# Moving the value products and the side steps to other chunk positions in a cross-attention and expert kernel

## Chip, cores and metric

The kernel runs on one core of a Trainium2 chip. The metric is the device time of one execution in microseconds. The engines are TensorE (PE; its weight loads are listed as PEld), VectorE (DVE), ScalarE (ACT), GpSimd (POOL) and SyncE (SP, which issues most DMAs). They run side by side and meet only at semaphores.

## What is computed

```python
# x (32, 100, 128), ctx (32, 1444, 128); 16 heads of 8; 8 experts, top 2
q = (layernorm(x) @ W_q.T)   # per batch 100 queries
k, v = ctx @ W_k.T, ctx @ W_v.T   # per batch 1444 keys and values
e = exp(clip(q k^T / sqrt(8), -50, 50)); attn = e / sum(e)
x = x + ((attn @ v) @ W_o.T)
z = layernorm(x)
p, idx = top_k(softmax(z @ gate_w), 2); w = p / sum(p)
x = x + sum_j w_j * (gelu(z @ w1[idx_j]) @ w2[idx_j])
```

All is in float32.

## The kernel before

The 32 batches run one after the other. The scores of a batch are 48 units (12 tiles of 128 keys times 4 groups of 4 heads), each one matmul with 400 columns into a PSUM bank. The units are cut into 20 chunks of 3 or 2 (`UNITS`). TensorE writes a chunk (`score_chunk`, L735), ACT takes its exponential from PSUM into the ring `probs` of 24 units (L949), and DVE clips it in place (L1094). TensorE then multiplies the clipped probabilities with the values: `weigh_values(p, h)` (L747) does half a tile, h from 0 to 23, as four 17-column matmuls that stand side by side in the array, accumulating in `o_sum`. A tile has two halves, and needs the clip of the chunk that holds its last unit.

The loop `attend` of TensorE goes over c, 0 to 19, the position. At c it issues in this order: the scores of chunk c + 1 (the scores have two sets of PSUM banks, so they wait for ACT's exponential of chunk c - 1), then the steps planned for c, then the halves h with `HALF_AT[h] == c`. A value of `HALF_AT` from 20 on means position value - 20 of the next batch.

The steps are what a batch needs beside scores and halves: `turn` k (transposing four tiles of the next batch's context, ACT copies them into `ctxT`, L909), `key` k (the key projection, L661, copied by ACT, split in two parts by DVE, and stacked by 4 DMAs on SP for each part of it), `value` k (the value projection, L672, copied by DVE, L1032), `query` (L666), all three kinds for the next batch; and for the batch before: `heads` (four transposes of the sums, L708), `queries` (transpose, L711), `project` (output projection and residual, L713; DVE and POOL then do the layer norm), `tokens` (transpose, L717), `gate` (L721) and `rank` (L728, L729), after which POOL sends the token rows to the experts' lists. `STEPS` gives their order, `STEP_AT` their positions. Each writes one of the two banks of `scratch`, in turn, and waits until the step two earlier has been emptied.

All engines build their own program from the same two tables with the function `planned`: ACT at position c does the exponential of chunk c and then its copies for the steps at c; DVE at c clips chunk c - 1 and then does its part of the steps at c. `take_sums` copies the finished `o_sum` of the batch before at the position behind the last half, and `norm_tokens`, `pick` and `second_share` stand one or two positions behind `project` and `gate` (`PROJECTED`, `GATED`). ACT overwrites a slot of the ring only when the halves that read it are done (`pv_done`).

In batch 0 the steps of the batch before are replaced with transposes of the normalized tokens (`norm`, L680). In the last batch only the steps of the batch before remain, and after it the rest of the halves and the last chain of steps follow. Then the routing table is built and 57 tiles of 128 rows go through the experts.

Of the kernel before, what the change touches and what calls it, by code (L numbers as in the profile page):

```python
# [48 lines left out]
def xattn_moe(nc, x, ctx, mask, W_q, W_k, W_v, W_o, gate_w, w1, w2, out):  # L49
# [17 lines left out]
    RING_UNITS = FIRST_UNIT[RING]  # L67
    SB0, SB1 = 3, 2
    HALVES = 2 * TILES
    HALF_AT = [6] * 6 + [11] * 5 + [14] * 4 + [18] * 5 + [21] * 4  # L70
    KC = 4
    KSTEPS = TILES // KC

# [30 lines left out]
    for k in range(KSTEPS):  # L104
# [3 lines left out]

    FINISH = [("heads", 0), ("queries", 0), ("project", 0), ("tokens", 0), ("gate", 0), ("rank", 0)]

    STEPS = [("turn", 0), ("turn", 1), ("heads", 0), ("value", 0), ("queries", 0), ("key", 0), ("project", 0),
             ("value", 1), ("key", 1), ("query", 0), ("turn", 2), ("tokens", 0), ("gate", 0), ("value", 2),
             ("key", 2), ("rank", 0)]
    STEP_AT = [0, 0, 3, 4, 5, 6, 8, 8, 10, 10, 13, 13, 15, 16, 17, 19]
    IN_LAST = [s in FINISH for s in STEPS]

    ALONE = PREPARE[7:9] + [("first query", n) for n in range(2)] + PREPARE[9:]

    FIRST_STEPS = [s if s in PREPARE else ("norm", QSTEPS - len(FINISH) + FINISH.index(s)) for s in STEPS]
    assert len(STEPS) == len(STEP_AT) and len(STEPS) % 2 == 0 and QSTEPS - len(FINISH) == 2  # L120
    PROJECTED, GATED = [STEP_AT[STEPS.index((name, 0))] for name in ("project", "gate")]

    def scratch_step(b, n):

        return len(STEPS) * b + len(ALONE) + n

    def scratch_use(b, n):

        use = len(ALONE) + n
        return use % 2, len(STEPS) // 2 * b + use // 2  # L130

    def planned(b, c):

        first = isinstance(b, int) and b == 0
        last = isinstance(b, int) and b == B - 1
        steps = [n for n in range(len(STEPS)) if STEP_AT[n] == c and (not last or IN_LAST[n])]
        return [((FIRST_STEPS if first else STEPS)[n], sum(IN_LAST[:n]) if last else n) for n in steps]
# [11 lines left out]
    def chunk_of(unit):  # L149

        return max(c for c in range(CHUNKS) if FIRST_UNIT[c] <= unit)
# [5 lines left out]
    def later(b, least=1):  # L157

        return not isinstance(b, int) or b >= least
# [7 lines left out]
    with es:  # L167
# [484 lines left out]
        def _(pe):  # L652
# [88 lines left out]
            def weigh_values(p, h):  # L741


                t, s = divmod(h, 2)
                for g in range(GROUPS):
                    u = (t * GROUPS + g) % RING_UNITS
                    last = nc.tensor.matmul(o_sum[32 * g:32 * g + VW, s * PQ:(s + 1) * PQ],  # L747
                                            v_ones[p][:, t, 2 * g + s, :],
                                            probs[:, u, s * PQ:(s + 1) * PQ],
                                            start=(t == 0 and s == 0), stop=(t == TILES - 1),  # L750
                                            skip_group_check=True)
                last.then_inc(pv_done, 1)
# [33 lines left out]
            def attend(i, p, b, last_one):  # L786
                for c in range(CHUNKS):
# [19 lines left out]
                    for h in range(HALVES):  # L807
                        if HALF_AT[h] == c:
                            pe.wait_ge(probs_ready, CHUNKS * b + chunk_of(h // 2 * GROUPS + GROUPS - 1) + 1)
# [5 lines left out]
                            weigh_values(p, h)  # L815
                        elif HALF_AT[h] == c + CHUNKS and later(b):
                            pe.wait_ge(probs_ready, CHUNKS * (b - 1) + chunk_of(h // 2 * GROUPS + GROUPS - 1) + 1)
# [9 lines left out]
            for h in range(HALVES):  # L827
                if HALF_AT[h] >= CHUNKS:
                    pe.wait_ge(probs_ready, CHUNKS * (B - 1) + chunk_of(h // 2 * GROUPS + GROUPS - 1) + 1)
# [168 lines left out]
        def _(dve):  # L998
# [97 lines left out]
            def take_sums(b):  # L1096

                dve.wait_ge(pv_done, HALVES * (b + 1))
                nc.vector.tensor_copy(o_raw[:], o_sum[:, 0:GQ]).then_inc(o_taken, 1)
# [103 lines left out]
            def attend(p, b):  # L1203
                for c in range(CHUNKS):
                    if c == HALF_AT[-1] + 1 - CHUNKS and later(b):
                        take_sums(b - 1)
# [142 lines left out]
```

## Time and profile before

| | us |
|---|---|
| median of 3 runs | 1089.36 |
| lowest and highest | 1088.67, 1090.64 |
| the profiled execution | 1090.64 |
| its span | 1088.7 |

The profile shows one execution. Its span is what lies between the first and the last instruction; the execution's own time has 1.9 us around it. In the rows the halves, keys, values and small projections show two records for a matmul, the scores and transposes one. Records of matmuls overlap, so a duration is best read from the start of one piece to the start of the next. Times stand in us from the start of the span.

### The profile page before, as it was taken

How to read it: one execution, taken by the hardware profiler on the slowest of the kernel's cores; microseconds unless marked ns; L12 is line 12 of the kernel's file. 1: busy time of each engine (PE TensorE's matmuls, PEld its weight loads, DVE VectorE, ACT ScalarE, POOL GpSimd, SP SyncE). 2: the span in 40 equal slices, each digit the busy share in tenths (PEclk: the TensorE clock that was granted, in tenths of full speed). 3: DMA queues.
4: the chain of work that ended last, by engine and by line, in shares of the span. 5: the costliest groups of instructions: out<-in, count | busy, mean ns of one | idle time of the engine just before them, and what ended most of it. 6: DMA issues, size and time to landing. Idle time of an engine off the chain costs nothing.

```text
span 1088.7 us, 32326 instructions
## 1 busy us (share of the span) xinstructions
PE 1007.0 (92%) x10544; PEld 767.3 (70%) x10545; DVE 765.7 (70%) x2084; ACT 755.7 (69%) x1088; POOL 222.7 (20%) x324
## 2 busy tenths in 40 slices
PE   3599999999999999999999999999999998499980
PEld 2477777777777777777777777777777775399980
DVE  3567777777777777777777777777777776344433
ACT  1477787777777777787777777777777786144430
POOL 2711111111111111111111111111111111155554
PEclk8699999999999999999999999999999999599995
DMA  6535555555555555555555555555555546122216
GB/s 172 160 128 179 176 180 177 175 177 177 177 175 178 175 177 175 177 175 176 176 176 176 176 175 173 174 174 174 173 173 174 173 150 189 28 70 64 66 43 181
DMA packets 144308, 172.71 MB, mean 159 GB/s; under 512 B 32224, under 2 KB 88548, under 8 KB 144276
## 3 DMA queue, kind: packets, MB, share of 16 engines
q1 hardware_dynamic: 139380, 165.67, 46.4%
q0 software_dynamic: 4896, 6.63, 2.1%
q8 instruction: 18, 0.29, 0.1%
q14 instruction: 14, 0.11, 0.0%
HBM read 36.83 MB, written 22.08 MB: 54 GB/s over the span
## 4 chain that ended last, share of the span: by engine, by line
PE 89%; DMA 3%; SPq 3%; POOL 2%; issue 1%; DVE 1%; ACT 1%; POOLq 0%; DVEq 0%; ACTq 0%
PE scores L735 31%; PE o_sum L747 26%; PE scratch L672 7%; PE scratch L661 7%; PE scores L854 5%; PE scores L865 5%; PE scratch L656 4%; DMA x_all<-in_x_dram 1%; PE scratch L708 1%; SPq L528 1%; POOL w_sb L590 1%; ACT probs L949 1%; PE scratch L717 1%; SPq L447 1%; PE scratch L713 1%
## 5 line engine op out<-in xcount | busy, mean ns | idle before, releaser
L949 ACT ACTIVATE probs<-scores 128x800 f32<-128x800 f32 (+1 forms) x640 | 596.7, 977 | 144.5 <-PE scores L735 143.7
L1094 DVE TENSOR_SCALAR probs<-probs 128x800 f32<-128x800 f32 (+1 forms) x640 | 401.3, 660 | 57.9 <-ACT probs L949 54.4
L735 PE MATMUL scores<-q_stack,k_stack 128*128 128x400 f32 x1536 | 423.3, 385 | 16.8 <-DVE mask_f L1081 11.3
L735 PEld LDWEIGHTS scores<-q_stack,k_stack 128*128 128x128 f32 x1536 | 250.0, 190 | 99.1 <-issue 49.5
L747 PE MATMUL o_sum<-probs,v_both 128*17 128x200 f32 x6144 | 291.3, 334 | 0.6 <-DVE probs L1094 0.6
L747 PEld LDWEIGHTS o_sum<-probs,v_both 128*17 128x17 f32 x6144 | 164.7, 97 | 120.4 <-DVE probs L1094 36.3
L615 POOL DMA_INDIRECT expert_rows<-rows,row_atu x64 | 75.0, 1172 | 483.0 <-DVE row_atu L1191 443.2
L672 PE MATMUL scratch<-w_turned,ctxT 128*128 128x128 f32 x768 | 102.2, 277 | 0.0
L672 PEld LDWEIGHTS scratch<-w_turned,ctxT 128*128 128x128 f32 x768 | 98.3, 193 | 0.3 <-ACT q_full L917 0.2
L661 PE MATMUL scratch<-ctxT,w_turned 128*128 128x512 f32 x186 | 90.7, 569 | 0.0
L913 ACT COPY k_full<-scratch 128x512 f32<-128x512 f32 (+1 forms) x93 | 52.1, 561 | 26.2 <-PE scratch L661 24.0
L1032 DVE COPY v_both<-scratch 128x512 f32<-128x512 f32 x93 | 64.2, 691 | 7.9 <-PE scratch L672 5.3
L639 POOL DMA_INDIRECT expert_outputs<-ctx_nat,tile_home x57 | 56.0, 983 | 64.3 <-DVE ctx_nat L1299 63.3
L1009 DVE TENSOR_TENSOR k_lo<-k_full,k_hi 128x512 fp32r<-128x512 f32 (+1 forms) x93 | 61.4, 660 | 3.2
L854 PE MATMUL scores<-ctxT 128*128 128x128 f32 x456 | 62.3, 281 | 0.0
L865 PE MATMUL scores<-w_sb,k_full 128*128 x456 | 61.3, 278 | 0.2 <-issue 0.2
L979 ACT ACTIVATE k_full<-scores 128x512 f32<-128x512 f32 x57 | 34.0, 597 | 38.7 <-PE scores L854 38.1
L854 PEld LDWEIGHTS scores<-ctxT 128*128 128x128 f32 x456 | 57.1, 197 | 0.4 <-issue 0.2
L1007 DVE CAST k_hi<-k_full 128x512 fp32r<-128x512 f32 (+1 forms) x93 | 38.2, 411 | 26.7 <-ACT k_full L913 26.7
L865 PEld LDWEIGHTS scores<-w_sb,k_full 128*128 128x128 f32 x456 | 56.1, 194 | 0.7 <-issue 0.5
L909 ACT COPY ctxT<-scratch 128x512 f32<-128x512 f32 (+1 forms) x93 | 49.2, 564 | 5.3 <-PE scratch L656 1.3
L605 POOL TENSOR_SCALAR rstd<-moments 100x1 f32<-100x1 f32 x32 | 7.7, 241 | 212.8 <-DVE moments L1134 212.8
(145 smaller groups left out, 751.1 us busy)
## 6 DMA issues: line engine op xcount, KB each, us to landing
k_stack<-k_hi SPq DMA_DIRECT2D x192, 256.0 KB, 2.9
k_stack<-k_lo SPq DMA_DIRECT2D x192, 256.0 KB, 3.0
expert_rows<-fill SPq DMA_DIRECT2D x32, 406.2 KB
xT_and_ctx<-in_ctx_dram SPq DMA_DIRECT2D x16, 704.0 KB
ctx_nat<-in_ctx_dram SPq DMA_DIRECT2D x16, 704.0 KB
q_rep<-q_parts SPq DMA_DIRECT2D x128, 50.0 KB
q_stack<-q_rep SPq DMA_DIRECT2D x128, 50.0 KB, 1.9
v_both<-expert_rows SPq DMA_DIRECT2D x57, 65.0 KB, 1.8
```

The lines of the kernel that those rows point to most:

```text
L615: nc.gpsimd.indirect_dma_start(out=expert_rows[0:E * CAP, :], out_offset=bass.IndirectOffsetOnAxis(ap=row_atu[:, k:k + 1], axis=0), in_=ro ...
L639: nc.gpsimd.indirect_dma_start(out=outputs[:, :], out_offset=bass.IndirectOffsetOnAxis(ap=tile_home[n][:], axis=0), in_=tile_out[n], in_of ...
L661: return nc.tensor.matmul(into[:, 0:KEYS[k]], w_turned[:, WK, :], ctxT[:, KEY_COLS[k]], start=True, stop=True)
L672: last = nc.tensor.matmul(scratch[:, j * P:(j + 1) * P], ctxT[:, t * P:(t + 1) * P], w_turned[:, WV, :], start=True, stop=True)
L735: last = nc.tensor.matmul(score_banks(c)[:, m, :], k_stack[p][:, g, t * P:(t + 1) * P], q_stack[p][:, :, g, :], start=True, stop=True)
L747: last = nc.tensor.matmul(o_sum[32 * g:32 * g + VW, s * PQ:(s + 1) * PQ], v_ones[p][:, t, 2 * g + s, :], probs[:, u, s * PQ:(s + 1) * PQ], ...
L854: last = nc.tensor.matmul(hidden_in[n % 2][:, c * P:(c + 1) * P], w1_tile[:, n % 2, c * P:(c + 1) * P], tileT[:, n % 2, :], start=True, st ...
L865: last = nc.tensor.matmul(y_in[n % 2], hiddenT[:, n % 2, c, :], w2_sb[:, bass.ds(expert, 1), c, :].rearrange("f o d -> f (o d)"), start=(c ...
L949: nc.scalar.activation(probs_of(c), score_banks(c), ACT.Exp, scale=SCALE).then_inc(exp_ready, 1)
L1009: nc.vector.tensor_tensor(k_lo[:, cols], k_full[:, k, 0:KEYS[k]], k_hi[:, cols].bitcast(F32), ALU.subtract).then_inc(k_split, 1)
L1032: nc.vector.tensor_copy(v_ones[p][:, k * KC:(k + 1) * KC, :, 0:2 * DH], scratch[:, bank, :].rearrange("p (t n d) -> p t n d", t=KC, n=PAIR ...
L1094: nc.vector.tensor_scalar(chunk, chunk, LOW, HIGH, ALU.max, ALU.min).then_inc(probs_ready, 1)
```

## The change

Two tables of positions are replaced. The number of halves and steps does not change, nor does their arithmetic. The halves, which stood at 5 positions (6, 11, 14, 18, 21), stand at 9 (5, 6, 8, 10, 12, 15, 18, 20, 22). Both keys 0 and 1 come before `heads`, all three values after `project`, the turns of tiles 0 and 1 no longer share a position, and `take_sums` moves from position 2 to 3, as it follows from `HALF_AT`.

```diff
-    HALF_AT = [6] * 6 + [11] * 5 + [14] * 4 + [18] * 5 + [21] * 4
+    HALF_AT = [5, 5, 6, 6, 8, 8] + [10] * 6 + [12, 15, 15, 15, 18, 18, 20, 20] + [22] * 4
...
-    STEPS = [("turn", 0), ("turn", 1), ("heads", 0), ("value", 0), ("queries", 0), ("key", 0), ("project", 0),
-             ("value", 1), ("key", 1), ("query", 0), ("turn", 2), ("tokens", 0), ("gate", 0), ("value", 2),
-             ("key", 2), ("rank", 0)]
-    STEP_AT = [0, 0, 3, 4, 5, 6, 8, 8, 10, 10, 13, 13, 15, 16, 17, 19]
+    STEPS = [("turn", 0), ("turn", 1), ("key", 0), ("key", 1), ("heads", 0), ("query", 0), ("queries", 0),
+             ("turn", 2), ("project", 0), ("key", 2), ("value", 0), ("tokens", 0), ("gate", 0), ("value", 1),
+             ("value", 2), ("rank", 0)]
+    STEP_AT = [0, 1, 2, 4, 4, 5, 8, 8, 9, 10, 12, 12, 13, 14, 17, 19]
```

## Rows read from the trace of the kernel before

**Rows 1.** The page, busy time, share of the span and instructions of each engine.
```profile
PE 1007.0 (92%) x10544; PEld 767.3 (70%) x10545; DVE 765.7 (70%) x2084; ACT 755.7 (69%) x1088; POOL 222.7 (20%) x324
```

**Rows 2.** Busy time in stretches of one batch: length, TensorE busy, clock, DMA.
```profile
494.43:521.89 27.46, 27.46 (x303) 1.00 0.53 177
...
878.86:905.00 26.14, 25.19 (x285) 1.00 0.55 189
```

**Rows 3.** Chain of waits, six-half groups of batches 1 and 31 (start, length).
```profile
82.65 2.16 PE o_sum L747 x48
...
905.00 2.15 PE o_sum L747 x48
```

**Rows 4.** TensorE's timeline from 500 to 526 us: start, us, operation, records.
```profile
500.52 0.81 PE L735 MATMUL scores<-q_stack,k_stack 128*128 128x400 f32 x3
501.26 1.89 PE L747 MATMUL o_sum<-probs,v_both 128*17 128x200 f32 x40
503.08 1.19 PE L735 MATMUL scores<-q_stack,k_stack 128*128 128x400 f32 x5
504.11 0.67 PE L656 MATMUL scratch<-ident,ctx_nat 128*128 128x128 f32 x4
...
505.34 1.55 PE L747 MATMUL o_sum<-probs,v_both 128*17 128x200 f32 x32
506.81 0.82 PE L735 MATMUL scores<-q_stack,k_stack 128*128 128x400 f32 x3
507.47 0.26 PE L721 MATMUL scratch<-gate_sb,zT 128*100 128x8 f32 x2
...
508.04 1.05 PE L672 MATMUL scratch<-w_turned,ctxT 128*128 128x128 f32 x8
508.97 0.64 PE L735 MATMUL scores<-q_stack,k_stack 128*128 128x400 f32 x2
...
516.82 1.40 PE L735 MATMUL scores<-q_stack,k_stack 128*128 128x400 f32 x5
518.05 0.60 PE L708 MATMUL scratch<-ident,o_raw 128*100 128x128 f32 x4
518.46 0.63 PE L735 MATMUL scores<-q_stack,k_stack 128*128 128x400 f32 x2
...
520.85 1.04 PE L661 MATMUL scratch<-ctxT,w_turned 128*128 128x512 f32 x2
521.83 2.23 PE L747 MATMUL o_sum<-probs,v_both 128*17 128x200 f32 x48
523.98 1.00 PE L735 MATMUL scores<-q_stack,k_stack 128*128 128x400 f32 x4
...
525.04 1.06 PE L672 MATMUL scratch<-w_turned,ctxT 128*128 128x128 f32 x8
525.85 1.16 PE L735 MATMUL scores<-q_stack,k_stack 128*128 128x400 f32 x5
```

**Rows 5.** Waits from 200 to 900 us: total us, times, longest.
```profile
PEld o_sum L747 <- DVE probs L1094: 29.0, 63, 0.8
PEld scores L735 <- ACT probs L949: 27.9, 99, 0.9
```

**Rows 6.** DVE's timeline, clips of chunks 1 and 2 of that batch.
```profile
517.45 1.41 DVE L1094 TENSOR_SCALAR probs<-probs 128x800 f32<-128x800 f32 x2
```

**Rows 7.** ACT's timeline, exponentials of chunks 10, 16, 1 and 2, 3, and 6.
```profile
499.30 1.17 ACT L949 ACTIVATE probs<-scores 128x1200 f32<-128x1200 f32 x1 [0.54 <-PE scores L735]
...
507.75 1.17 ACT L949 ACTIVATE probs<-scores 128x1200 f32<-128x1200 f32 x1 [0.47 <-PE scores L735]
...
515.42 1.92 ACT L949 ACTIVATE probs<-scores 128x800 f32<-128x800 f32 x2
...
517.57 0.84 ACT L949 ACTIVATE probs<-scores 128x800 f32<-128x800 f32 x1 [0.23 <-issue]
...
520.81 1.17 ACT L949 ACTIVATE probs<-scores 128x1200 f32<-128x1200 f32 x1
```

## Prediction

> **What bounds the kernel now.** I read the busy shares first. TensorE is busy 92% of the span, DVE 70% and ACT 69% [rows 1]. A busy TensorE can still be a waiting one, so the question is whether its stream has gaps. The comparison of stretches shows that one batch takes 27.46 us and that TensorE's records cover all of it at the full granted clock [rows 2]. The chain of waits confirms the period: the six-half group of `o_sum` matmuls starts at 82.65 us in batch 1 and at 905.00 us in batch 31, 30 batches later (822.35 us; the last of them is shorter, 26.14 us [rows 2, 3]). So the attention loop is paced by TensorE, and whatever changes in its period counts about 30 times. Everything behind the loop (gate chain, experts, the final sums) is untouched.
>
> TensorE's own timeline then says what the 27.46 us consist of [rows 4]. I use c for the chunk position (the loop over `CHUNKS`), "half" for one call of `weigh_values` (four 17-column products side by side, 8 records), and "group" for halves that stand behind one another.
>
> **Price of a group of halves.** Groups of 6, 5 and 4 halves last 2.15, 1.82 and 1.47 us from their start to the next score matmul (521.83 to 523.98, 501.26 to 503.08, 505.34 to 506.81). The slope is 0.34 us a half; what is left is 0.11 to 0.12 us a group. Around it two more pieces are lost. In front: three scores that run into a group take 0.74 us (500.52 to 501.26), three that run into the gate step take 0.66 us (506.81 to 507.47), so 0.08 us. Behind: five scores after a group take 1.03 us (503.08 to 504.11) and three take 0.66 us, so one score is 0.185 us and a stretch of scores after a group has a start of about 0.105 us, a weight load with nothing over it. Together 0.115 + 0.08 + 0.105 = 0.30, I take 0.31 us a group [rows 4].
>
> Is that a wait, or the price of switching? The wait list blames DVE's clip and ACT's exponentials for the weight loads around the groups [rows 5], so it has to be checked. Before the group at 521.83 the clips of chunks 1 and 2, all that its first four halves need, had ended at 518.86 [rows 6]. The scores at 523.98 need chunk 6's exponential, which ended at 520.81 + 1.17 = 521.98, two us earlier [rows 7]. Yet the leftover is the same 0.11 to 0.12 us in all three groups. It is a price of the switch. The Trainium skill (TensorEngine Tiling (Array Packing), section Tiling Modes, Key Properties) says that changing the tiling mode drains TensorE; by that rule each of a group's two switches costs, whoever is ready, and the trace agrees with its 0.31 us at groups whose operands had waited for microseconds. If the rule did not hold here and the loss were the named waits, more groups would cost nothing, which is the rival below that ends faster.
>
> **The change part by part.** No instruction is added or taken away: 48 scores, 24 halves and the 16 steps of a batch stay, and so do the DMAs. Only their positions move, and with them every wait.
>
> 1. *Number of groups.* Before, the halves stand at five positions (6, 11, 14, 18, and 21, which is position 1 of the next batch). After, at nine: 5, 6, 8, 10, 12, 15, 18, 20 and 22. Scores stand between any two of them. Four more groups: 4 x 0.31 = +1.24 us a batch. Six of the nine now follow a step instead of scores (before: one, behind key 0). Steps with 128 columns leave for scores at no loss (value, 525.04 to 525.85, 0.81 us, plus the 0.1 us start of the scores, is what its eight matmuls take), so the switch is paid behind them too. If it were not, the entry of 0.08 us would fall away: low bound 0.23 us a group, 0.92 us; high bound 0.34, 1.36 us.
>
> 2. *Steps.* Positions that interrupt the scores by a step or a group number 16 before and 16 after. No cost.
>
> 3. *Waits for exponentials that vanish.* Chunk c+2's scores wait for chunk c's exponential. Where the wait is real, the load starts 0.05 us after ACT ends. Before this happens four times a batch. (a) Chunk 4: five scores take 1.24 us (516.82 to 518.05) instead of 1.03, exponential over at 517.34 [rows 4, 7]: 0.20 us. (b) Chunk 5, behind `heads`: load at 518.46, exponential of chunk 3 over at 518.41: 0 to 0.1, I take 0.08. (c) Chunk 12: load at 500.52, exponential over at 500.47: 0 to 0.2, I take 0.15. (d) Chunk 18: the value step at 508.04 takes 0.93 us instead of 0.81, exponential over at 508.92: 0.12. Sum 0.55 us, bounds 0.32 to 0.62. (a) and (b) come from two copies of `ctxT` right behind one another on ACT (both turns at position 0), (c) from key 1 and query at the same position. The new order spreads them over positions 0, 1, 2, 4 and 5, and puts halves at 15, ahead of chunk 17. I count all four as gone.
>
> 4. *Waits that appear.* For each chunk c the work between its last score and chunk c+2's scores must cover 0.28 us (507.47 to the exponential at 507.75), the exponential (1.17 us for 3 units, 0.84 for 2), 0.05 and a bare load of 0.10: 1.60 or 1.27 us [rows 4, 7]. That work is the steps and halves at c-1 and c and the scores of c+1. In the new order the smallest are: chunk 14, gate 0.20 + two scores 0.37 + value 0.91 = 1.48 against 1.60, a stall of 0.12; chunk 4, 0.37 + key 1 0.90 (key 0's 0.98 up to 521.83 less a switch of 0.08) + heads 0.41 = 1.68 against 1.60; chunk 7, two halves 0.99 + 0.37 = 1.36 against 1.27; chunk 16, three halves 1.33 + 0.37 = 1.70 against 1.60; chunk 17, 0.37 + 0.91 = 1.28 against 1.27. The same reckoning gives 0.12 us for (d) above, which is what was measured. So 0.12, and 0.03 for the four that stand within 0.1 us: +0.15 us, bounds 0.1 to 0.6.
>
> 5. *Waits of halves for clips.* Before, each half stands at least two positions behind the last chunk its tile needs. After, the halves of tile 5 stand at 10 and need chunk 9, and the first of tile 6 at 12 needs chunk 11: one position. At 10 there are still the scores of chunk 11, key 2 and four halves (0.37 + 0.74 + 1.36 us; key 2 has 420 columns, key 0 512) between the exponential and the need, at 12 two scores, a value step and the tokens step (1.4 us), against a clip of about 0.6 us. Covered, cost 0; if DVE is late by a value copy (0.7 us) it is still covered at 10 and about even at 12. Queued behind the clip on DVE are the split of key 2 and the value copy, needed by nobody for positions.
>
> 6. *Ring, scratch, chains.* ACT overwrites a probability slot only after its halves: every half is still issued four or more positions ahead of that. The scratch users of one bank stay at least one position apart, `heads` to `queries` has four positions, `tokens` to `gate` one, `gate` to `rank` six. `norm_tokens` stays two positions behind `project`. Keys are stacked earlier on SP, with more room than now. All hidden; uncovered, one of them would cost some 0.2 us a batch.
>
> Sum for a batch: +1.24 - 0.55 + 0.15 = +0.84 us, 30 batches: +25.2. Batch 0 gets three more groups, 0.93 us, and has its own waits: about +1.2. The last batch waits for ACT and has less TensorE work, so about +0.3. Total +26.7 on the profiled execution's 1090.6: 1117.3. That execution is 1.3 above the median of the three runs shown, so 1116.0.
>
> **Rivals.**
> A, the above: switches cost more than the waits give back. 1116, own range 1105 to 1125.
> B, slower still: the new order also meets new waits, at the four boundaries within 0.1 us and at position 12 for the clip. DVE's copies of value 0 and key 2 stand close to clips there. With 0.65 instead of 0.15 us of new waits a batch, 15 us more: 1131. Against it: ACT is busy only 69% and DVE 70%.
> C, the other side, faster: the 0.31 us a group is no price of the switch but hides in waits that occur anyway (the wait list names DVE and ACT for it [rows 5]). Then only the stalls count: -0.55 + 0.15 = -0.40 us, 30 times -12: 1077. It decides if a group costs under 0.10 us (0.40 / 4). Against it stand three equal leftovers with operands ready 2 to 3 us before.
> D, no measurable change: groups behind a step are nearly free and all stalls vanish; that needs about 0.10 to 0.15 us a group. 1090.
>
> **How the numbers follow.** A 0.76, B 0.14, C 0.07, D 0.03. The prediction is A's 1116. Low: 4 x 0.23 - 0.62 + 0 = +0.30 us a batch gives 1099; high end of the bounds 1.36 - 0.32 + 0.6 gives 1139. I take 1100 to 1130, which leaves C, D and the outer part of B outside. The least that a measurement of this kernel can tell from no change is about 0.2%. Faster 0.08, same 0.03, slower 0.89.
>
> **What would show it.** After: a batch of 28.1 to 28.5 us; nine groups of halves in it, a group of two lasting 0.79 to 0.80 us from start to start (2 x 0.34 + 0.115), a single one 0.45; no load 0.05 us behind an exponential for chunks 4, 5, 12, 18, one for chunk 16. Wrong if: two-half groups last 0.70 us or less (C); if loads of `v_both` at position 10 or 12 start right behind a clip, or chunks 6, 9, 18, 19 behind an exponential (B); or if the two-position reckoning misses because ACT's backlog, which it ignores, is larger in the new order.

## Result and profile after

The changed kernel takes 1108.3 us (median of 4 runs, 1107.36 to 1109.66) against 1089.36. The ratio, taken over more executions than these (19 of the changed kernel), is 1.0168, 95% interval 1.0155 to 1.018; the two medians alone give 1.0174. It is slower, by 19 us where 27 were forecast (1116, range 1100 to 1130); 1108.3 also lies inside A's own range of 1105 to 1125.

The page's line of busy shares, which answers to [rows 1], and the comparison of two batches after (length, TensorE busy, clock, DMA), which answers to [rows 2]:

```profile
PE 1029.4 (93%) x10544; PEld 756.1 (68%) x10545; DVE 759.5 (69%) x2084; ACT 769.2 (69%) x1088; POOL 245.8 (22%) x324
```

```profile
483.56:511.75 28.19, 28.19 (x303) 1.00 0.51 171
511.75:539.92 28.17, 28.17 (x302) 1.00 0.51 171
```

DVE and ACT are about as busy as before (DVE 70% and then 69%, ACT 69% in both), and TensorE's share even rose a little (1007.0 of 1088.7 us is 92.5%, 1029.4 of 1107.9 us is 92.9%), while the kernel became slower. A batch takes 28.2 us instead of 27.46, and in both profiles TensorE's records cover all of it. From the first score of one batch to that of the next the median is 28.20 us after and 27.46 before: +0.74 us, where the forecast had +0.84.

TensorE's timeline of one such batch (start, us, operation, records), to be read beside [rows 4]:

```profile
504.75 0.46 PE L666 MATMUL scratch<-xT_and_ctx,w_turned 128*128 x2
505.14 0.87 PE L747 MATMUL o_sum<-probs,v_both 128*17 128x200 f32 x16
505.94 0.63 PE L735 MATMUL scores<-q_stack,k_stack 128*128 128x400 f32 x2
506.50 0.87 PE L747 MATMUL o_sum<-probs,v_both 128*17 128x200 f32 x16
507.31 1.00 PE L735 MATMUL scores<-q_stack,k_stack 128*128 128x400 f32 x4
...
508.24 0.67 PE L656 MATMUL scratch<-ident,ctx_nat 128*128 128x128 f32 x4
508.84 0.87 PE L747 MATMUL o_sum<-probs,v_both 128*17 128x200 f32 x16
509.64 0.82 PE L735 MATMUL scores<-q_stack,k_stack 128*128 128x400 f32 x3
...
511.68 2.23 PE L747 MATMUL o_sum<-probs,v_both 128*17 128x200 f32 x48
513.83 1.18 PE L735 MATMUL scores<-q_stack,k_stack 128*128 128x400 f32 x5
...
515.74 0.25 PE L717 MATMUL scratch<-ident,rows 100*128 100x100 f32 x1
515.92 0.53 PE L747 MATMUL o_sum<-probs,v_both 128*17 128x200 f32 x8
516.38 0.82 PE L735 MATMUL scores<-q_stack,k_stack 128*128 128x400 f32 x3
517.04 0.26 PE L721 MATMUL scratch<-gate_sb,zT 128*100 128x8 f32 x2
517.15 0.61 PE L735 MATMUL scores<-q_stack,k_stack 128*128 128x400 f32 x2
517.60 1.05 PE L672 MATMUL scratch<-w_turned,ctxT 128*128 128x128 f32 x8
518.54 0.81 PE L735 MATMUL scores<-q_stack,k_stack 128*128 128x400 f32 x3
519.28 1.21 PE L747 MATMUL o_sum<-probs,v_both 128*17 128x200 f32 x24
```

The groups of halves are what was forecast. Two halves (16 records) last 0.80 us to the next score matmul (505.14 to 505.94) and again 0.81 (506.50 to 507.31), one half 0.46 (515.92 to 516.38), six 2.15 (511.68 to 513.83): 0.34 us a half and 0.12 a group. Where scores run into a group, they take the 0.08 us more: three take 0.74 us (518.54 to 519.28) against 0.66 into the gate step (516.38 to 517.04).

The one wait that was forecast to appear is there too. ACT's timeline after, in the same batch:

```profile
504.01 0.59 ACT L913 COPY k_full<-scratch 128x512 f32<-128x512 f32 x1
...
517.31 1.90 ACT L949 ACTIVATE probs<-scores 128x1200 f32<-128x1200 f32 x2 [0.29 <-PE scores L735]
```

The two exponentials of chunks 14 and 15 begin at 517.31; the first takes 1.17 us as those in [rows 7], so it ends at 518.48, and the scores of chunk 16 load 0.05 us later, at 518.53 to 518.54. The value step ahead of them takes 0.94 us (517.60 to 518.54) instead of 0.81: 0.13 us, forecast 0.12. Three of the four old waits are gone and the fourth is down to a trace: the loads of chunks 4, 5, 12 and 18 stood 0.05 us behind their exponentials before, and stand 0.94, 0.21, 2.08 and 0.06 us behind them now (medians over 28 batches). Chunk 18 was one of the four reckoned to stand within 0.1 us; in some batches its load still follows at 0.05 us, but hardly late. The trace of the kernel before has two more loads close behind their exponential that the prediction did not count, those of chunk 15 (0.05 us) and chunk 2 (0.06). At chunk 15 nothing is lost: `tokens` ahead of it takes 0.08 us, as it does in halves_only, where that load stands 0.58 us behind. What chunk 2 loses, if anything, is not known. After, the two stand 0.10 and 0.62 us behind.

The rest of the time: from the first score to batch 31's, the loop is 21.4 us longer; batch 31 itself to its last half is 1.1 us shorter, and the part behind it 0.9 us shorter, in one profiled execution of each. That last number means little: in the profiles of the ten kernels of this study, all with the same code there, this part takes 161.7 to 163.8 us from the end of the last half.

### The profile page after: what moved, and what is told of

Same layout as the page of the kernel before. It is cut to its first block, busy times and chain, and to the rows that moved or that the text cites. A ratio compares the mean times of both kernels' runs of the same rounds, so it can differ in the third digit from the quotient of the medians.

```text
span 1107.9 us, 32396 instructions
## 1 busy us (share of the span) xinstructions
PE 1029.4 (93%) x10544; PEld 756.1 (68%) x10545; DVE 759.5 (69%) x2084; ACT 769.2 (69%) x1088; POOL 245.8 (22%) x324
## 4 chain that ended last, share of the span: by engine, by line
PE 90%; DMA 3%; SPq 2%; DVE 1%; issue 1%; ACT 1%; POOL 0%; POOLq 0%; DVEq 0%; ACTq 0%
PE scores L735 31%; PE o_sum L747 26%; PE scratch L672 7%; PE scratch L661 7%; PE scores L854 5%; PE scores L865 5%; PE scratch L656 4%; DMA x_all<-in_x_dram 1%; PE scratch L708 1%; SPq L528 1%; PE scratch L666 1%; SPq L447 1%; PE scratch L713 1%; ACT probs L949 1%; PE scratch L729 1%
## 5 line engine op out<-in xcount | busy, mean ns | idle before, releaser
L949 ACT ACTIVATE probs<-scores 128x800 f32<-128x800 f32 (+1 forms) x640 | 615.0, 974 | 166.4 <-PE scores L735 163.5
L735 PE MATMUL scores<-q_stack,k_stack 128*128 128x400 f32 x1536 | 414.3, 379 | 14.2 <-DVE mask_f L1081 11.3
L1094 DVE TENSOR_SCALAR probs<-probs 128x800 f32<-128x800 f32 (+1 forms) x640 | 396.2, 654 | 19.3 <-ACT probs L949 14.8
L735 PEld LDWEIGHTS scores<-q_stack,k_stack 128*128 128x128 f32 x1536 | 247.5, 189 | 115.0 <-issue 103.8
L747 PE MATMUL o_sum<-probs,v_both 128*17 128x200 f32 x6144 | 316.0, 335 | 0.1
L747 PEld LDWEIGHTS o_sum<-probs,v_both 128*17 128x17 f32 x6144 | 151.0, 97 | 132.4 <-issue 72.5
L909 ACT COPY ctxT<-scratch 128x512 f32<-128x512 f32 (+1 forms) x93 | 52.1, 560 | 20.3 <-PE scratch L656 20.1
L605 POOL TENSOR_SCALAR rstd<-moments 100x1 f32<-100x1 f32 x32 | 17.0, 532 | 209.4 <-DVE moments L1134 209.4
```

Of the source, the lines that this page charges most:

```text
L735: last = nc.tensor.matmul(score_banks(c)[:, m, :], k_stack[p][:, g, t * P:(t + 1) * P], q_stack[p][:, :, g, :], start=True, stop=True)
L949: nc.scalar.activation(probs_of(c), score_banks(c), ACT.Exp, scale=SCALE).then_inc(exp_ready, 1)
L1094: nc.vector.tensor_scalar(chunk, chunk, LOW, HIGH, ALU.max, ALU.min).then_inc(probs_ready, 1)
```

## Experiments

S is the theory of the prediction: a fixed price for each group plus waits that follow from how much work stands between a chunk's scores and those two chunks later. W says the price of a group is a wait in disguise, N that only the number of groups counts. All edits are to the two tables only.

**One group more, nothing else.**

```diff
-    HALF_AT = [6] * 6 + [11] * 5 + [14] * 4 + [18] * 5 + [21] * 4
+    HALF_AT = [6] * 4 + [7] * 2 + [11] * 5 + [14] * 4 + [18] * 5 + [21] * 4
```

> The kernel before with one group of six halves cut in two, four at position 6 and two at 7, with two score matmuls between; steps untouched. Theory S (a group of halves has a fixed price of 0.31 to 0.32 us, whoever is ready): 32 batches with one more group, about +10 us, 1099 us, period 27.46 + 0.32 = 27.78 us. Rival W (the loss around a group is a wait for DVE's clip or ACT's exponential that occurs anyway): no change, 1089 us, period 27.46.

Measured: 1098.29 us, ratio 1.0092 (1.0075 to 1.0109); the median period 27.78 us, +0.316. TensorE's timeline of this kernel at positions 6 and 7:

```profile
526.92 1.55 PE L747 MATMUL o_sum<-probs,v_both 128*17 128x200 f32 x32
528.40 0.63 PE L735 MATMUL scores<-q_stack,k_stack 128*128 128x400 f32 x2
528.96 0.87 PE L747 MATMUL o_sum<-probs,v_both 128*17 128x200 f32 x16
529.76 0.65 PE L735 MATMUL scores<-q_stack,k_stack 128*128 128x400 f32 x2
```

Six halves in one group took 2.15 us up to the next scores and were ready to go on (521.83 to 523.98 in [rows 4]). Here four take 1.48 and two take 0.80, which is 2.28, and the two scores between last 0.56 us (528.40 to 528.96) for 0.37 us of work. 0.13 + 0.19 = 0.32 us. No matmul was added and no operand came later. S holds at this place, W would have had 0. The edit also cuts a run of four scores in two, so the 0.32 us is the price of a group with scores on both sides of it; what a group costs behind a step is not measured here.

**The new halves with the old steps.** `HALF_AT` of the changed kernel, `STEPS` and `STEP_AT` of the kernel before.

> The new positions of the halves with the old steps. Theory S with the two-position reckoning (between a chunk's scores and those two chunks later there must be 1.60 or 1.27 us of other work): positions 4, 7, 14 lose their halves or steps and chunk 16's scores wait 1 to 2 us for ACT, with further waits at chunks 0, 9 and 14: period 30 to 32 us, 1170 to 1230 us. Rival N (only the number of groups matters, waits are small change): 27.46 + 1.29 = 28.7 us a batch, 1129 us.

Measured: 1210.32 us, ratio 1.1115 (1.1096 to 1.1134), period 31.14 us (the median; every fourth or fifth batch takes 32.7). TensorE's timeline at positions 13 to 15, and ACT's:

```profile
505.71 0.82 PE L735 MATMUL scores<-q_stack,k_stack 128*128 128x400 f32 x3 [0.29 <-ACT probs L949]
506.37 0.67 PE L656 MATMUL scratch<-ident,ctx_nat 128*128 128x128 f32 x4
506.97 0.30 PE L717 MATMUL scratch<-ident,rows 100*128 100x100 f32 x1
507.06 0.61 PE L735 MATMUL scores<-q_stack,k_stack 128*128 128x400 f32 x2
508.86 1.28 PE L735 MATMUL scores<-q_stack,k_stack 128*128 128x400 f32 x3 [1.19 <-ACT probs L949]
```

```profile
507.08 0.51 ACT L909 COPY ctxT<-scratch 128x420 f32<-128x420 f32 x1 [0.69 <-PE scratch L656]
507.49 0.25 ACT L924 COPY zT<-scratch 128x100 f32<-128x100 f32 x1
507.62 1.19 ACT L949 ACTIVATE probs<-scores 128x1200 f32<-128x1200 f32 x1
```

At 505.71 stand the scores of chunk 14, then turn 2 and tokens, then two scores of chunk 15, and then nothing: position 14 has lost its halves. Chunk 16's scores need chunk 14's exponential, and ACT begins that at 507.62, behind its two copies for the steps at position 13. It ends at 508.81, the load is at 508.86, and TensorE has stood still for 1.2 us. The loads of chunks 0, 3, 9 and 14 stand 0.05 us behind their exponentials too; chunk 3 was not among those expected.

**The new steps with the old halves.** The other way round: `STEPS` and `STEP_AT` of the changed kernel, `HALF_AT` of the kernel before.

> The new steps with the old positions of the halves, five groups. Theory S with the two-position reckoning: position 3 is empty and position 5 has only the query, so chunk 5 waits about 1.2 us, chunk 18 with 16 and 17 empty about 1.2, chunks 7, 11, gate about 0.5 to 0.8 each: period 30 to 32 us, 1170 to 1230 us. Rival N (the new steps take the four old waits away, and the group count is the old one): 27.46 - 0.4 = 27.06 us a batch, 1077 us.

Measured: 1214.19 us, ratio 1.1155 (1.1136 to 1.1173), period 31.56 us (the mean; batches alternate between 31.51 and 31.60). TensorE's timeline, two of its waits:

```profile
511.47 1.18 PE L735 MATMUL scores<-q_stack,k_stack 128*128 128x400 f32 x5
513.71 0.63 PE L735 MATMUL scores<-q_stack,k_stack 128*128 128x400 f32 x2 [1.06 <-ACT probs L949]
...
523.11 1.11 PE L735 MATMUL scores<-q_stack,k_stack 128*128 128x400 f32 x3
525.16 0.64 PE L735 MATMUL scores<-q_stack,k_stack 128*128 128x400 f32 x2 [0.94 <-ACT probs L949]
```

513.71 is chunk 18, behind two positions without steps and halves (15 and 16; the expectation named 16 and 17), 525.16 chunk 5, both with a wait of about 1 us, at the chunks that the reckoning named. Each table alone costs 11 to 12%, both together 1.7%. N had 1129 for the first and 1077 for the second; it is out. The two tables are one schedule: halves stand where steps leave a gap for ACT.

**Where the forecast was 0.10 us a batch too high.** In the changed kernel four records of turn 2 stand directly in front of two halves (508.24 to 508.84 above). The turn's last transpose has 36 rows, and before it stood in front of `tokens`.

```diff
-    STEPS = [..., ("queries", 0), ("turn", 2), ("project", 0), ...]
+    STEPS = [..., ("turn", 2), ("queries", 0), ("project", 0), ...]
```

> The changed kernel with turn 2 issued ahead of queries at position 8, so the 36-row transpose no longer stands directly in front of the halves. If the 0.10 us a batch by which the forecast was too high came from two switches falling together there (36-row transpose and halves), this costs 0.1 to 0.2 us a batch, +3 to +5 us on the changed kernel's 1108.3: 1111 to 1114 us. If not (the saving is elsewhere): unchanged within 1 us.

Measured: 1113.56 us (ratio to the kernel before 1.0238, 1.0221 to 1.0255), 5.3 us above the changed kernel; the period is 28.37 us, +0.17. Its timeline at position 8:

```profile
509.41 0.67 PE L656 MATMUL scratch<-ident,ctx_nat 128*128 128x128 f32 x4
510.01 0.30 PE L711 MATMUL scratch<-ident,attn 100*128 100x100 f32 x1
510.24 0.87 PE L747 MATMUL o_sum<-probs,v_both 128*17 128x200 f32 x16
```

The turn takes 0.60 us in both. `queries`, one transpose of 100 rows, took 0.09 us between scores and turn; between the 36-row transpose and the halves it takes 0.23. That is 0.14 of the 0.17 us, in this place: the halves directly behind turn 2 pay less for the switch. That the 36 rows are the reason is argued, not tested alone. What speaks for it in the changed kernel: a turn of four full tiles takes 0.36 us in front of scores (526.80 to 527.16) and 0.53 in front of halves (524.82 to 525.35), 0.17 more. Turn 2 has less to transpose, takes 0.60, and takes no more in front of halves than in front of `queries`; it looks as if it had a switch inside it already.

**The query's late start.** In the changed kernel `query` stands at position 5 and uses the scratch bank that key 1 used at position 4. ACT's copy of key 1 ends at 504.60 (504.01 + 0.59), and the query starts at 504.75 and takes 0.39 us.

```diff
-    STEP_AT = [0, 1, 2, 4, 4, 5, 8, 8, 9, 10, 12, 12, 13, 14, 17, 19]
+    STEP_AT = [0, 1, 2, 4, 4, 6, 8, 8, 9, 10, 12, 12, 13, 14, 17, 19]
```

> The changed kernel with the query step at position 6 instead of 5. In its trace the query starts about 0.1 us late, 0.14 us behind ACT's copy of key 1 out of the same scratch bank. If that is a wait for the bank, it goes: 28.20 - 0.09 = 28.11 us a batch, 1105.5 us. If it is something of the query step itself (its address in a register, its short matmuls): 1108.3 us, no change.

Measured: 1106.54 us (ratio to the kernel before 1.017, 1.0154 to 1.0186), period 28.13 us, 0.07 less than the changed kernel's. At position 6 the query takes 0.30 us up to the halves:

```profile
504.31 0.36 PE L666 MATMUL scratch<-xT_and_ctx,w_turned 128*128 x2
504.61 0.87 PE L747 MATMUL o_sum<-probs,v_both 128*17 128x200 f32 x16
```

So it was a wait for the bank. The period carries this verdict; the 1.8 us between the two medians is near what the runs scatter (all 19 of the changed kernel lie between 1105.94 and 1109.66, the four of this one between 1106.01 and 1107.29).

**Schedules from the reckoning.** If S is right, a schedule can be worked out that has few groups and no waits.

```diff
+    HALF_AT = [6] * 5 + [11] * 5 + [14] * 4 + [16] * 4 + [21] * 6
+    STEPS = [("turn", 0), ("turn", 1), ("heads", 0), ("value", 0), ("query", 0), ("key", 0), ("queries", 0),
+             ("project", 0), ("value", 1), ("turn", 2), ("key", 1), ("tokens", 0), ("key", 2), ("gate", 0),
+             ("value", 2), ("rank", 0)]
+    STEP_AT = [0, 0, 3, 3, 4, 5, 5, 7, 8, 10, 10, 13, 13, 15, 18, 19]
```

> New positions for both tables, chosen by the reckoning: five groups of halves (6, 11, 14, 16, 21), and steps placed so that every chunk has 1.60 or 1.27 us of other work between its scores and those two chunks later. Theory S (period = work without waits, 26.87 us, plus 0.32 us for each group beyond five, plus the waits): the four waits for ACT of the kernel before go, 0.55 us a batch, period 26.9 us, about 1072 us. Rival N (the number of groups alone sets the period, the waits of before cost nothing that can be had back): five groups, so 27.46 us and 1089 us as before.

Measured: 1077.73 us, ratio 0.9908 (0.9894 to 0.9921), period 27.18 us. Faster, by 0.28 us a batch where 0.55 were expected. The loads of chunks 0 and 15 still stand 0.05 us behind their exponentials. At chunk 15 this looks like a loss of 0.13 us, as key 2 takes 0.53 us up to the scores:

```profile
525.24 0.89 PE L661 MATMUL scratch<-ctxT,w_turned 128*128 128x420 f32 x2
525.77 0.73 PE L735 MATMUL scores<-q_stack,k_stack 128*128 128x400 f32 x2
526.43 1.55 PE L747 MATMUL o_sum<-probs,v_both 128*17 128x200 f32 x32
```

The next experiment, where this load stands 0.89 us behind its exponential, shows that it is none: there key 2 takes 0.40 us and the two scores 0.79 (504.54, 504.94, 505.73), together 1.19 us, as here (525.24 to 526.43). The value step ahead of chunk 0 takes its usual 0.81 us as well. The two turns at position 0 take 0.87 us instead of 0.79. The rest of the missing 0.27 us was not taken apart; a part of it is that the waits of the kernel before were worth less than 0.55 us (see step 3 below).

```diff
-    HALF_AT = [6] * 5 + [11] * 5 + [14] * 4 + [16] * 4 + [21] * 6
+    HALF_AT = [6] * 5 + [11] * 3 + [12] * 2 + [14] * 4 + [16] * 4 + [21] * 6
```

> fit_a with the group at 11 cut in two (three halves at 11, two at 12). fit_a should have almost no waits for ACT, so a price that was a wait in disguise would not show. Theory S: +0.32 us a batch on fit_a, +10 us. Rival W: no change against fit_a.

Measured: 1087.94 us, ratio to the kernel before 0.9994 (0.9985 to 1.0004), 10.2 us above fit_a; period 27.51 us, +0.33. The price of a group with scores on both sides is the same at another place, in another schedule. It alone takes back all that fit_a had gained.

```diff
+    HALF_AT = [6] * 5 + [10] * 5 + [13] * 3 + [16] * 4 + [18] * 2 + [21] * 5
+    STEPS = [("turn", 0), ("turn", 1), ("heads", 0), ("value", 0), ("key", 0), ("turn", 2), ("queries", 0),
+             ("value", 1), ("project", 0), ("key", 1), ("key", 2), ("query", 0), ("tokens", 0), ("value", 2),
+             ("gate", 0), ("rank", 0)]
+    STEP_AT = [0, 0, 3, 3, 5, 6, 8, 8, 9, 12, 12, 13, 14, 14, 16, 19]
```

> A second schedule by the same reckoning, six groups of halves (6, 10, 13, 16, 18, 21), with turn 2 standing behind no group but ahead of nothing either. Theory S: 26.87 + 0.32 for the sixth group, no waits above 0.1 us: 27.2 us a batch, about 1081 us. Rival N (groups alone, from 27.46): 27.78 us, 1099 us.

Measured: 1073.46 us, ratio 0.986 (0.9845 to 0.9875), the fastest of all: 15 us below the kernel before and 35 below the changed one. The sentence on turn 2 in the expectation is wrong: in this schedule turn 2 stands at position 6, directly in front of five halves, which by the experiment turn_first is worth 0.17 us, and 26.87 + 0.32 - 0.17 = 27.02. That sum was set up after the result, and the same 26.87 missed fit_a by 0.3 us, so its agreement with the trace is no test of it. Two batches of this kernel's trace (length, TensorE busy, clock, DMA):

```profile
507.86:561.88 54.02, 54.02 (x597) 1.00 0.53 178
```

54.02 / 2 = 27.01 us.

## Why the prediction was right, and where it was off

The sign and the range held, and so did the mechanism: more groups cost more than the vanished waits gave back. Some terms were mis-sized and partly cancelled. By the steps:

*TensorE's stream paces the loop, and its period counts 30 times.* Right. +0.74 us a batch, 21 to 22 us over the loop.

*Step 1, a group costs 0.31 us, four more cost 1.24.* Right for the price of a group between scores: it is 0.32 and 0.33 us where one was added (split_6_7, fit_a_split). It is no wait: in both no operand came later. The Trainium skill (TensorEngine Tiling (Array Packing), section Tiling Modes, Key Properties) says a change of tiling mode drains TensorE. The two runs agree with it in so far as going in and out costs 0.32 to 0.33 us with everything ready; how much of that is a drain they do not separate. The step had priced every entry alike, and behind steps that does not hold. `tokens` takes 0.10 us more in front of halves than in front of scores (515.74 to 515.92, against 0.08), the query 0.03 to 0.06 more (0.30 in query_6, against 0.27 before, 500.25 to 500.52, and 0.24 in fit_a), and turn 2 none, by which it saves 0.17 us a batch (turn_first). So the 1.24 us for the groups in their new places is not confirmed to better than about 0.1 us.

*Step 3, four waits of 0.55 us vanish, and step 4, one of 0.12 comes.* None of the four is left at its size, and the new one is at the chunk that was named, with 0.13 us. Their 0.55 was too much. Three sizes agree with the same pieces elsewhere: 0.21 at chunk 4, 0.07 at chunk 5 (`heads` 0.41 against 0.36, its two scores 0.47 against 0.45) and 0.12 at chunk 18. But chunk 12 was put at 0.15, with bounds of 0 to 0.2, and the query ahead of it takes 0.27 us, against 0.24 in fit_a, where the load behind it is not held up: 0.03 us by this comparison, 0.43 in all. With 0.55 the terms would close on the measured 0.74 us: 4 x 0.316 - 0.17 + 0.07 + 0.13 - 0.55 = 0.74. With 0.43 they give 0.86. The open 0.12 us fits the cheaper entries behind steps but was not isolated, and the close agreement at 0.55 is luck. As the load of chunk 15 shows in fit_a, a load right behind ACT's end tells that it waited, not that TensorE lost the time.

*Step 5, halves need not wait for clips.* Right: the halves of tile 5 start 0.56 us after the end of the clip they need, and the one at position 12 also 0.56 us. The nearest before was 0.61 us, those of tile 9; none waits.

*Step 6, scratch, ring and chains cost nothing.* Wrong by 0.07 us a batch: key 1 at 4 and query at 5 share a bank, and the query waits for ACT's copy (query_6). The step had looked at positions and not at which copy ACT has reached.

*The sum.* 0.84 was 0.10 too high. The two terms that were tested one by one, -0.17 and +0.07, come to that, but this is the whole account only if steps 1 and 3 hold at their sizes. Step 3 does not, by 0.12 us, so something else, probably in step 1, offsets it. The loop has 3.5 of the 8 us between forecast and result (25.2 forecast, 21.7 measured). The rest is at the edges, priced at +1.5 us and measured at -2.5: first score 0.2 us earlier, batch 0 0.4 us shorter, batch 31 1.1 us shorter, the part behind it 0.9 us shorter. For batch 31 the trace shows a reason. TensorE waits for ACT there, and halves at more positions fill those waits. Its waits before and after, from TensorE's timeline (in brackets the idle time and what ended it):

```profile
898.78 0.81 PE L735 MATMUL scores<-q_stack,k_stack 128*128 128x400 f32 x3 [0.52 <-ACT probs L949]
...
903.64 0.81 PE L735 MATMUL scores<-q_stack,k_stack 128*128 128x400 f32 x3 [0.43 <-ACT probs L949]
...
908.65 1.36 PE L735 MATMUL scores<-q_stack,k_stack 128*128 128x400 f32 x5 [0.34 <-ACT probs L949]
910.74 0.82 PE L735 MATMUL scores<-q_stack,k_stack 128*128 128x400 f32 x3 [0.72 <-ACT probs L949]
...
914.88 0.63 PE L735 MATMUL scores<-q_stack,k_stack 128*128 128x400 f32 x2 [0.29 <-ACT probs L949]
...
918.99 1.36 PE L735 MATMUL scores<-q_stack,k_stack 128*128 128x400 f32 x4 [0.69 <-ACT probs L949]
...
923.97 0.87 PE L747 MATMUL o_sum<-probs,v_both 128*17 128x200 f32 x16 [0.56 <-DVE probs L1094]
```

```profile
924.87 0.81 PE L735 MATMUL scores<-q_stack,k_stack 128*128 128x400 f32 x3 [0.46 <-ACT probs L949]
...
937.37 0.82 PE L735 MATMUL scores<-q_stack,k_stack 128*128 128x400 f32 x3 [0.66 <-ACT probs L949]
...
940.83 0.64 PE L735 MATMUL scores<-q_stack,k_stack 128*128 128x400 f32 x2 [0.56 <-ACT probs L949]
```

2.99 us in six waits for ACT before and 0.56 in one for a clip, 1.68 in three after. The prediction's lowest sum for a batch, +0.30 us, also took new waits at 0, although it had just bounded them from below at 0.1; the range does not hang on it. The other edges are single executions and stay open; first scores fell between 40.9 and 42.4 us in the profiles of all these kernels, though the code ahead of them is the same.

*Rivals.* B (0.65 us of new waits) did not come: 0.13 + 0.07. C (the price hides in waits) would have been 1077 and is refuted by both splits. D needed a group at 0.10 to 0.15 us, and the two splits have 0.32 and 0.33.

## What to carry to other kernels

When an engine's records cover the whole period, list the period by group and find the part of each group that does not grow with its length; switches between array shapes are such a part and are paid per group, so put small column-tiled products together. Then check, for each position, what the partner engine needs between one use of a double buffer and the next, its queue of copies included, since filler that is moved away from a thin place costs more than the switches did. Two tables that describe one order are changed and tested together: each of these alone was 11 to 12% slower, both 1.7%, and a pair worked out from the two rules 1.4% faster.

## What the runs showed of the hardware

- One more group of 17-column matmuls, cut into a run of full-width scores, costs TensorE 0.32 us (split_6_7) and 0.33 us (fit_a_split) beyond its matmuls, with all operands ready.
- A step whose last transpose has 36 rows, directly in front of such a group, saves 0.17 us against a 100-row transpose standing between them (turn_first).
- A weight load that starts 0.05 us behind ACT's end has waited, but the batch need not be longer for it: with key 2 ahead of it the stretch took 1.19 us with the load held up (fit_a) and without (fit_a_split).
- TensorE's busy share reads 100% over a batch of the kernel before in which it loses 0.07, 0.12 and 0.21 us to waits for ACT, and it rose when more switches were paid (92.5% to 92.9%): it says nothing about either.
